# Copying the layer norm 2 rows of slot n-1 before norming slot n

**Profile.** The page is one execution under the profiler, slowest core; times in us unless marked ns, Lnnn a source line. Parts: engine busy times, 40 slices in busy tenths (PEclk is TensorE's granted clock), DMA queues, the critical chain, the costliest instruction groups (busy, mean ns, idle before and its releaser), DMA issues.

```text
span 2413.8 us, 30039 instructions; the slowest of 8 cores (2368.9 to 2413.8 us)
## 1 busy us (share of the span) xinstructions
PE 2207.3 (91%) x11456; PEld 1115.6 (46%) x11456; DVE 543.6 (23%) x1169; ACT 453.6 (19%) x882; POOL 165.1 (7%) x316
## 2 busy tenths in 40 slices
PE   5988999898899647669999999999999999999999
PEld 3654555565565313234444444444444444444444
DVE  4545444344444412210010010100100100000000
ACT  4644333333333312121000000000000000000000
POOL 0000000000000100000000000000000011111110
PEclk9999999999999868889999999999999999999999
DMA  9365585877959673214444444454444455757574
GB/s 242 109 99 91 92 72 80 81 87 76 81 75 108 105 148 105 91 49 70 78 74 76 79 79 72 77 79 76 74 78 79 76 96 78 144 79 144 86 137 96
DMA packets 210731, 224.36 MB, mean 93 GB/s; under 512 B 158240, under 2 KB 158368, under 8 KB 205472
## 3 DMA queue, kind: packets, MB, share of 16 engines
q0 software_dynamic: 44928, 134.24, 36.6%
q1 hardware_dynamic: 165664, 88.20, 20.2%
HBM read 302.09 MB, written 16.78 MB: 132 GB/s over the span
## 4 chain that ended last, share of the span: by engine, by line
PE 84%; SPq 7%; DMA 4%; DVE 3%; issue 2%; ACT 1%; DVEq 0%; ACTq 0%
PE psC L336 11%; PE psB L435 9%; PE psE L453 9%; PE psA L435 9%; PE psC L453 9%; PE psC L332 7%; SPq L799 6%; PE psE L477 5%; PE psC L477 5%; PE psB L477 5%; PE psA L477 5%; PE psE L382 2%; PE psA L409 2%; DMA pte<-p 2%; PE psB L409 2%
## 5 line engine op out<-in xcount | busy, mean ns | idle before, releaser
L332 PE MATMUL psC<-wv,h 128*128 128x256 bf16 x2048 | 245.7, 277 | 0.0
L336 PE MATMUL psC<-h,wk 128*128 128x512 bf16 x1024 | 234.8, 383 | 0.3 <-DVE v L541 0.3
L435 PE MATMUL psB<-h,wg 128*128 128x512 bf16 x1024 | 229.0, 382 | 0.0
L453 PE MATMUL psE<-h,wu 128*128 128x512 bf16 x1024 | 226.4, 379 | 0.8 <-ACT h L740 0.8
L435 PE MATMUL psA<-h,wg 128*128 128x512 bf16 x1024 | 226.4, 379 | 0.0
L453 PE MATMUL psC<-h,wu 128*128 128x512 bf16 x1024 | 226.4, 379 | 0.0
L332 PEld LDWEIGHTS psC<-wv,h 128*128 128x128 bf16 x2048 | 202.7, 99 | 37.5
L435 PEld LDWEIGHTS psB<-h,wg 128*128 128x128 bf16 x1024 | 101.0, 99 | 122.4 <-issue 3.4
L453 PEld LDWEIGHTS psE<-h,wu 128*128 128x128 bf16 x1024 | 100.3, 98 | 121.4 <-issue 1.0
L435 PEld LDWEIGHTS psA<-h,wg 128*128 128x128 bf16 x1024 | 100.1, 98 | 120.9
L453 PEld LDWEIGHTS psC<-h,wu 128*128 128x128 bf16 x1024 | 100.0, 98 | 121.0
(11 more groups left out here) (93 smaller groups left out, 1798.6 us busy)
## 6 DMA issues: line engine op xcount, KB each, us to landing
wg<-wg_t POOLq DMA_DIRECT2D x64, 512.0 KB, 6.0
wu<-wu_t POOLq DMA_DIRECT2D x64, 512.0 KB, 6.0
wd<-wd_t POOLq DMA_DIRECT2D x128, 256.0 KB, 4.4
xt<-xp SPq DMA_DIRECT2D x16, 1024.0 KB, 9.4
wv<-wv_t POOLq DMA_DIRECT2D x8, 1024.0 KB, 26.7
wk<-wk_t POOLq DMA_DIRECT2D x16, 512.0 KB, 5.7
wq<-wq_t POOLq DMA_DIRECT2D x16, 512.0 KB, 8.9
wo<-wo_t POOLq DMA_DIRECT2D x16, 512.0 KB, 20.1
```

The lines of the kernel that those rows point to most:

```text
L332: mm = pe.matmul(unit_bank(k, u, 256), sb["h1"][:, c, b * 128:(b + 1) * 128], sb["wv%d" % (a % 2)][:, c, :], start=(c == 0), stop=(c == NK ...
L336: mm = pe.matmul(unit_bank(k, u), w[:, c, :], sb["h1"][:, c, b * 512:(b + 1) * 512], start=(c == 0), stop=(c == NKT - 1))
L435: mm = pe.matmul(gate_pair(k, hc)[:, half * 512:(half + 1) * 512], sb["wg%d" % par][:, c, :], sb["h2"][:, c, half * 512:(half + 1) * 512], ...
L453: mm = pe.matmul(up_pair(k, hc)[:, half * 512:(half + 1) * 512], sb["wu%d" % par][:, c, :], sb["h2"][:, c, half * 512:(half + 1) * 512], s ...
```

**Old kernel.**

| what | value |
|---|---|
| measured time, median of 3 | 2416.44 us |
| profiled execution, its own time | 2415.33 us |
| its span on the slowest core (core 3) | 2413.8 us |
| spans of the 8 cores | 2368.9 to 2413.8 us |
| PE busy | 2207.3 us (91%) |
| VectorE busy | 543.6 us (23%) |
| ScalarE busy | 453.6 us (19%) |
| chain that ended last, PE share | 84% |
| granted TensorE clock, slowest core | 0.963 of full speed |

**Reference program.**

```python
x = x + attn(layernorm(x), wq, wk, wv, wo)
h = layernorm(x)
x = x + (silu(h @ w_gate.T) * (h @ w_up.T)) @ w_down.T
```

**Patch.** In the loop over the slots, ScalarE's program had `ln_rows` of slot n followed by the copies of slot n-1 (as the first item of the next turn). It now has the copies of slot n-1 first and `ln_rows` of slot n second. The same instructions run, with the same waits; only their order on ScalarE differs, for slots 1 to 7. The copies of slot 7, behind the first `silu`, stay where they were.

```diff
     for slot in range(NQ):
-        if slot >= 2:
-            h2_copies(slot - 2)
+        if slot >= 1:
+            h2_copies(slot - 1)
         ln_rows(NKT + slot, sb["x2t%d" % (slot % 2)], sb["h2tm%d" % (slot % 2)])
-    h2_copies(NQ - 2)
```

**Outcome.** Change in run time: -2.5%.

| | before | after |
|---|---|---|
| measured time, median of 4 runs | 2409.38 us | 2343.74 us |
| lowest and highest | 2396.87 and 2424.59 us | 2341.39 and 2352.54 us |
| span of the slowest core in the profiled run | 2413.8 us (core 3) | 2342.1 us (core 5) |
| PE busy | 2207.3 us (91%) | 2193.6 us (94%) |
| first output projection matmul to first gate matmul | 186.9 us | 124.1 us |

The ratio of the times is 0.9747, 95% interval [0.9695, 0.9799]: 66 us less. (Some executions of the kernels here were disturbed, with a lower clock on one die; all times from here on are of undisturbed ones.)

What follows compares the result with a forecast made beforehand. The prediction took TensorE as the output projection's bottleneck, standing still at each slot for a copy out of psE. From 2416 us it took 50 us of waiting and 10 us of clock, giving 2356 us, range 2336 to 2374.

Steps and rivals of the forecast that it cites:

- 50 us of waiting: Output projection, TensorE's wait for the psE copy: seven waits of 7.96 us each shrink by 7.2 us, 50 us in all.
- 10 us of clock: Output projection, transposes and matmuls behind each wait: perhaps 1.5 of 2.1 us comes back in each of seven slots, 10 us.
- what would be left of each wait: TensorE's wait for a copy out of psE in the output projection: about 0.6 to 0.9 us instead of 7.96 us.
- The norm stays off the path: ScalarE in the output projection: copies end before VectorE's statistics arrive, and the norm's transposes come a slot later; no added time.
- The strongest way to no gain: Output projection: late residual loads and x2 stores give back 8 us per slot, ending about 2416 us; chance of same time 0.05.
- A slot shrank to 15.7 us (forecast: 16.5): One slot of the output projection: shrinks from 25 to some 16.5 us.
- its DMA share rose from 0.23 to 0.38 (forecast: 0.36): DMA share of an output projection slot: rises from 0.23 to an estimated 0.36, which fits.

Runs made afterwards that it cites:

- run 32: Not a label but verb and count in "TensorE run 32 extra matmuls": order of before, plain transfers, 32 extra matmuls in each of seven waits; 2351.90 us.

**Why the prediction was right.**

The prediction was 2356 us, 60 us less than the 2416.44 us known then; measured were 2343.74 us, 66 us less than the 2409.38 us of before. It named two terms, 50 us of waiting and 10 us of clock, and both are there. "The stage" below is the output projection, from its first matmul to the first gate matmul: 186.9 us before, 124.1 us after.

**The main cause: TensorE waited for a copy that stood behind a norm.** In each of seven slots TensorE transposed two groups into the two PSUM banks kept for that (psE) and then waited 7.96 us for a copy out of them. The copy was ready, but ScalarE was held by the norm listed ahead of it, which waited for VectorE's statistics. With the copies first the wait is 0.60 us, and TensorE's eight waits for such a copy fall from 56.3 to 4.8 us. With only the two copies that free the banks moved ahead, the kernel took 2301.84 us, against 2301.19 us with all four (both with the attention probabilities moved by plain transfers, with which the order of before, norm first, took 2365.15 us). With that order kept and four banks for the transposes instead of two it took 2301.28 us. So it was the wait for a bank, and nothing else about the order on ScalarE.

The page "Perfetto Trace Analysis" of the Trainium skill says under Optimization Strategy that the same gap, repeating on the engine that should be saturated, can mean too little SBUF or PSUM for the next tile. The run with four banks agrees, since its slots have no gap; the run with the copies moved shows that two banks were nearly enough once they were emptied in time.

**The size of the wait, forecast at 50 us, measured 51.5 us.** The prediction took what would be left of each wait, 0.6 to 0.9 us, from the eighth wait of the trace before, the one with no norm ahead of its copies: 56.3 - 7 x 7.96 = 0.6 us. After the change all eight read 0.6 us, and 7 x (7.96 - 0.60) = 51.5. The same trace held a case without the obstacle, and it gave the size of what is left.

**The clock, forecast at 10 us, measured 13.7 us: a term that was sized too small.** Before, the granted clock of the stage was 0.86, and the 32 matmuls behind each wait took 8 to 9.4 us where the next 32 took 6.92; after, the clock is 1.00 and they take 6.91 us. The stage and the first gate product gave 65.2 us, of which 51.5 were waiting; 13.7 are left for the clock, 2.0 us in a slot. The prediction read 2.1 us in a slot off the trace and then, without saying why, took only about 1.5 of it. A run that kept the late copies but had TensorE run 32 extra matmuls in each wait separates the two terms (the attention probabilities moved by plain transfers here too): its clock stayed at 1.00 and it took 2351.90 us, 13.3 us less than the 2365.15 us without the extra matmuls and 50.7 us more than the 2301.19 us with the copies first. The matmuls behind a wait ran at the lower of the two levels, 1.2 GHz, until the clock was granted in full again: in one slot before the change the granted clock is 0.51 in the first 4.2 us behind the wait (1028.2 to 1032.4 us) and 1.00 from 1032.6 us on. What TensorE had done before was nothing, for 7.96 us.

The page "TensorE: Matmul & The Clock Gate" of the Trainium skill says in Part 1 that the throttled clock is the default and activity releases it. The run with the extra matmuls agrees: activity of no use kept the clock at 1.00.

**The norm stays off the path, as forecast.** After the four copies ScalarE still waits 2.03 us for VectorE's statistics, so the copies take time in which ScalarE had been idle.

**The strongest way to no gain did not come about.** It was that residual loads (the rows of x that VectorE adds) and stores of the sums (x2), asked for at one and a half times the rate, would land late and hold VectorE's adds. A slot shrank to 15.7 us (forecast: 16.5) and its DMA share rose from 0.23 to 0.38 (forecast: 0.36); the residual loads landed in 7.7 us at the median instead of 6.8, and VectorE's adds waited for TensorE alone.

**The distance between 2356 and 2343.74 us** is 7 us of starting point (the median before was 2416.44 us in the three runs known then, 2409.38 us with the fourth), 3.7 us of clock and 1.5 us of waiting. That the whole time fell by as much as the stage and the first gate product, 65.6 and 65.2 us, is in part luck: seven later runs of the kernel before lay between 2393.94 and 2423.94 us, median 2403.17 us, by which the change is worth 59 us. The stage is the firmer measure: it became 62.4 to 62.9 us shorter on each of the eight cores.

**What to carry to other kernels.**

On an engine that works in order, look at what stands ahead of each instruction that empties a buffer for TensorE: an instruction that waits for a later result holds the copy back although the engine is idle, and the trace shows it as TensorE waiting for ScalarE while ScalarE waits for VectorE. Price such a wait at its length, less what will be left of it, plus the clock behind it: here 7.96 - 0.60 us plus 2.0 us. Another order and more buffers cure the same wait, and the second can move it elsewhere: with four banks each slot was 1 us shorter, and one new wait gave all of it back.

**What the runs showed of the hardware that was not expected.**

The prediction had neither of these. 224 extra matmuls whose results nobody reads made the kernel 13.3 us faster, because the matmuls behind them ran at full clock. A wait of 1.06 us behind a busy TensorE left the granted clock at 1.00 in every slot of that run; the 4.78 us wait of the run with four banks was followed by 16 matmuls in 5.74 us instead of 3.61, at a granted clock of 0.50 in the first 3.4 us.

With plain transfers in place of the transposing ones the eight cores of the kernel in the order of before lay between 2357.4 and 2363.6 us in the profiled execution, where those of the kernel before lay between 2368.9 and 2413.8 us. The spread from core to core comes with the transposing transfers of attention; what in them makes it stays open.
